# Twelve warm-up products in front of the Kcq products, and key transposes moved ahead of the first queries

## The chip, the cores and the metric

The kernel runs on one core of a Trainium2 chip. Its time is the device time of one execution in microseconds. Before the change it is 359.66 us, the median of 3 runs (359.18 to 360.46).

## The reference, cut to what matters

One layer: cross attention over a compressed context, then a mixture of eight experts of which a router picks three of seven beside a shared one. Inputs are 8 batches of 56 tokens (256 wide) and 1500 context rows (64 wide) for each batch.

```python
q_hk = (hidden_q @ Wq.T).reshape(b, s, H, K)
q_big = jnp.einsum('bshk,hkq->bshq', q_hk, w_kc_q)
kv_rope = kv_c * cos[None] + _rotate_half(kv_c) * sin[None]
q_r = jnp.einsum('bshq,hqr->bhsr', q_big, W_qr)
k_r = jnp.einsum('bld,hdr->bhlr', kv_rope, W_kr)
scores = jnp.einsum('bhsr,bhlr->bhsl', q_r, k_r)
attn = jax.nn.softmax(scores, axis=-1)
ctx_c = jnp.einsum('bhsl,bld->bhsd', attn, kv_rope)
...
```

The four weights W_kr, W_qr, w_kc_q and Wq do not depend on the tokens, so the kernel multiplies them together first, and takes the queries from the one folded matrix.

## The kernel before, in words

Each engine has its own written-out program, and semaphores order them. There is no planner: the order of the calls in each engine's program is the order of the work. Names and lines:

- **Fold of the weights** (PE). Heads go in 8 pairs p. Step 0 (L977) multiplies Wqr by Wkr, step 1 (L987) that by Kcq, four products of 128 columns a pair, two of them side by side in the two column halves of the array. Step 2 (L992) transposes, step 3 (`fold3`, L1013) multiplies by Wq, four pairs in each call, two products of 256 columns a pair, and step 4 (`fold4`, L1022) transposes again. After every step ACT and DVE copy the results from PSUM, even pairs on ACT and odd pairs on DVE (step 2 on ACT alone); `folded(s, p)` is PE's wait for such a copy. These copies are L477 on ACT (one helper line for all ACT copies) and L699 on DVE. Pair p works in bank p.
- **Warm-up** (`keep_warm`, L970): products of the identity with itself into bank 7, which nobody reads. WARM_UP is 9. It is called with 9 at the start, with 4 before PE waits for Kcq, and with 4 before `fold3(0)`.
- **Loads** (SP, one queue, in this order): Wkr, Wqr, x, Kcq, cosine and sine tables, keys of batch 0, Wq in four transfers (the first two are what `fold3(0)` waits for, the others `fold3(1)`), keys of batch 1. Then SP waits for the rope of batch 0 and copies it to V, loads Wo, and so on.
- **Keys of batch 0.** DVE applies the rope (L718 to L721), ACT makes the f16 high half (`k_hi`), POOL the low half (`low`, L406). PE transposes the 12 tiles in two calls `kt(0, 0, 0)` and `kt(0, 0, 1)` (L1063) into banks 6 and 7 (AUX). ACT copies the first six to K_both, DVE the other six (L819). `fold3(1)` writes banks 6 and 7 again, so it waits for both copies in front of pair 6.
- **First queries.** `q_two(half)` (L1032) makes the queries of batches 0 and 1 from four pairs of the folded matrix. `spread_two(half)` takes them out: on ACT two copies to Q_hi, one to a staging tile and one to another; on DVE two twin copies inside Q_hi (L811); POOL makes the low halves (`low_two`, L433, L435), and behind `low_two(0)` the rope of batch 1 (L395 to L400).
- **First row maxima.** `first_row(i)` is a product of 128 queries with 500 keys (L1075), which DVE reduces (L727). `q_rest(p)` (L1041) makes the queries of the other six batches between them.
- Then the loop over the batches begins: scores (L1228, L1229), exponentials on ACT (L617), values (L1100), sums on DVE and POOL. The experts (L1199, L1213) end the kernel.

The order on PE around the change:

```python
folded(0, PAIRS - 1)
keep_warm(WARM_UP // 2)
pe.wait_ge(in_kcq, 16)
...
fold3(0)
fold4(0)
q_two(0)
kt(0, 0, 0)
kt(0, 0, 1)
fold3(1)
first_row(0)
first_row(1)
fold4(1)
```

On ACT `spread_two(0)` stands in front of `kt(0, 0, 0)`, and on DVE `spread_two(0)` in front of the K_both copy.

Of the kernel before, what the change touches and what calls it, by code (L numbers as in the profile page):

```python
# [36 lines left out]
WARM_UP = 9  # L37
# [44 lines left out]
def fold_on_act(s, p):  # L82

    return s == 2 or p % 2 == 0


def folds_until(s, p):

    return sum(fold_on_act(*f) == fold_on_act(s, p) for f in FOLDS[:FOLDS.index((s, p)) + 1])
# [8 lines left out]
def build(nc, x, ctx, wqr, wkr, kcq, wq, kckv, wo, w_exp, gate_w, gate_b, biases, before, cos, sin, out):  # L98
    es = ExitStack()
    with es:  # L100
# [93 lines left out]
        def two(half):  # L194
            return TWO_BANKS[half][:, 0:HALF].rearrange("p (n b s) -> p n b s", n=PAIRS // 2, b=2)

        def rest(p):
            return REST_BANKS[p % 4][:, 0:REST * SEQ].rearrange("p (b s) -> p b s", b=REST)
# [276 lines left out]
        def _(act):  # L475
            def copy(to, of, **k):
                return nc.scalar.activation(to, of, ACT.Copy, **k)  # L477

            def k_hi(n, c):

                b = 2 * n + c
                act.wait_ge(rope_ready, b + 1)
                if c >= 1:
                    act.wait_ge(kt_made, 2 * b)
                copy(K_split[:, :, 0:DC], roped[:]).then_inc(k_hi_ready, 1)

            def kt(n, c, i):

                b = 2 * n + c
                act.wait_ge(kt_made, 2 * b + i + 1)  # L490
                of = AUX[i][:, :].bitcast(F16).rearrange("p (t k) -> p t k", k=128)[:, 0:6, 0:KP]
                copy(K_both[c % 2][:, 6 * i:6 * i + 6, :], of).then_inc(kt_ready, 1)
# [51 lines left out]
            def fold(s, p):  # L544

                act.wait_ge(fold_made, FOLDS.index((s, p)) + 1)
                to, of = fold_to[s](p)
                if len(to.shape) == 3:
                    of = of.rearrange("p (c n) -> p c n", c=2)
                copy(to, of).then_inc(fold_act, 1)  # L550

            def spread_two(half):

                act.wait_ge(two_made, half + 1)
                part = HALVES[half]
                part = slice(part[0], part[-1] + 1)
                for j in range(2):
                    copy(Qh[0:64, 0, j, part], two(half)[64 * j:64 * j + 64, :, 0], scale=QS).then_inc(q0_hi_ready, 1)
                copy(stage_two[:, part], two(half), scale=QS)
                copy(Sh[:, 1, part], two(half)[:, :, 1], scale=QS).then_inc(two_staged, 1)  # L560
# [18 lines left out]
            for half, part in enumerate(HALVES):  # L579
                for s in (3, 4):  # L580
                    for p in part[0::2]:
                        fold(s, p)
                spread_two(half)
                if half == 0:
                    kt(0, 0, 0)
            for p in range(PAIRS):
                act.wait_ge(q_made, p + 1)
                copy(stage_q[:, p], rest(p), scale=QS)
                copy(Sh[:, 2:, p], rest(p), scale=QS).then_inc(q_staged, 1)
                if p == 6:  # L590
                    k_hi(0, 1)
# [69 lines left out]
        def _(dve):  # L661
# [31 lines left out]
            def fold(s, p):  # L693

                dve.wait_ge(fold_made, FOLDS.index((s, p)) + 1)
                to, of = fold_to[s](p)
                if len(to.shape) == 3:
                    of = of.rearrange("p (c n) -> p c n", c=2)
                nc.vector.tensor_copy(to, of).then_inc(fold_dve, 1)  # L699
# [102 lines left out]
            def first_row(i):  # L802
                reduce_chunk(0, 0, i, MXQ * FIRST_ORDER[i // MXQ] + i % MXQ)

            def spread_two(half):

                part = HALVES[half]
                part = slice(part[0], part[-1] + 1)
                for j in range(2):
                    dve.wait_ge(q0_hi_ready, 2 * half + j + 1)  # L810
                    nc.vector.tensor_copy(Qh[64:128, 0, j, part], Qh[0:64, 0, j, part]).then_inc(q0_hi_twin, 1)  # L811

            x_flat = x_sb[:, :, :].rearrange("p i d -> p (i d)")
            for s in (3, 4):
                for p in HALVES[0][1::2]:
                    fold(s, p)
            spread_two(0)
            dve.wait_ge(kt_made, 2)
            nc.vector.tensor_copy(K_both[0][:, 6:12, :],  # L819
                                  AUX[1][:, :].bitcast(F16).rearrange("p (t k) -> p t k", k=128)[:, 0:6, 0:KP]).then_inc(kt_ready, 1)  # L820
            for i, s in ((0, 3), (2, 4)):
                for p in HALVES[1][1::2]:
                    fold(s, p)
                first_row(i)
                first_row(i + 1)
# [135 lines left out]
        def _(pe):  # L961
            def folded(s, p):

                pe.wait_ge(fold_act if fold_on_act(s, p) else fold_dve, folds_until(s, p))

            pe.wait_ge(consts_ready, 1)
            def keep_warm(times):

                for i in range(times):
                    nc.tensor.matmul(banks[7][:, 0:128], ident[:], ident[:], start=True, stop=True)  # L970
# [7 lines left out]
                                            Wkr[:, p, :], start=True, stop=True)  # L978
                last.then_inc(fold_made, 1)
            folded(0, PAIRS - 1)  # L980
            keep_warm(WARM_UP // 2)
            pe.wait_ge(in_kcq, 16)
            for p in range(PAIRS):
                folded(0, p)
# [18 lines left out]
            def fold3(half):  # L1003

                pe.wait_ge(in_wq[half], 32)
                for p in HALVES[half]:
                    folded(2, p)
                    if p < TT:
                        pe.wait_ge(xt_act, p + 1)
                    if p == 6:  # L1010
                        pe.wait_ge(kt_ready, 2)
                    for j in range(2):
                        last = nc.tensor.matmul(banks[p][64 * j:64 * j + 64, 0:DM], A2[:, p, 64 * j:64 * j + 64],  # L1013
                                                Wq[:, p + PAIRS * j, :], start=True, stop=True)
                    last.then_inc(fold_made, 1)

            def fold4(half):

                for p in HALVES[half]:
                    folded(3, p)  # L1020
                    for c in range(2):
                        last = nc.tensor.transpose(banks[p][:, 128 * c:128 * c + 128], A3T[:, p, 128 * c:128 * c + 128], ident[:])  # L1022
                    last.then_inc(fold_made, 1)

            def q_two(half):

                folded(4, 2 + half)
                for p in HALVES[half]:
                    folded(4, p)
                    for c in range(2):  # L1030
                        at = 2 * SEQ * (p % 4)
                        last = nc.tensor.matmul(TWO_BANKS[half][:, at:at + 2 * SEQ], A3[:, p, c, :], xnT[:, c, 0:2 * SEQ],  # L1032
                                                start=(c == 0), stop=(c == 1))
                last.then_inc(two_made, 1)
# [21 lines left out]
            def kt(n, c, i):  # L1056

                b = 2 * n + c
                if i == 0:
                    pe.wait_ge(k_lo_ready, b + 1)  # L1060
                for t in range(6 * i, 6 * i + 6):
                    to = AUX[t // 6][:, :].bitcast(F16)[:, 128 * (t % 6):128 * (t % 6) + KP]
                    last = nc.tensor.transpose(to, K_split[:, t, :], ident16[0:KP, 0:KP])  # L1063
                last.then_inc(kt_made, 1)
# [58 lines left out]
            def first_row(i):  # L1123

                if i == 0:
                    pe.wait_ge(q0_hi_twin, 2)
                if i == 2 * MXQ:
                    pe.wait_ge(q0_hi_twin, 4)
                max_chunk(0, 0, i, MXQ * FIRST_ORDER[i // MXQ] + i % MXQ)

            fold3(0)
            fold4(0)
            q_two(0)
            kt(0, 0, 0)
            kt(0, 0, 1)
            fold3(1)
            first_row(0)
            first_row(1)
# [202 lines left out]
```

## Time and profile before

| what | value |
|---|---|
| median of 3 runs | 359.66 us (359.18 to 360.46) |
| the profiled execution | 360.2 us |
| its span, first to last instruction | 358.4 us |
| mean granted clock of TensorE | 0.99 |
| PE busy | 337.0 us (94%) |
| DVE busy | 264.1 us (74%) |
| ACT busy | 193.4 us (54%) |
| POOL busy | 194.4 us (54%) |

Times inside the execution are counted from the start of the span. PE is the matrix engine's products, PEld its weight loads, DVE, ACT and POOL the other engines, SP the queue that issues the transfers. A float32 product stands in the trace as two records, so the 32 Kcq products are 64 records; a transpose is one. A name such as "bank<-W,G" says what is written from what; "L987" is the line in the kernel. The chain follows the work that ended last back from its end: each piece was released by the one in front of it. A full clock of 1.00 is 2.4 GHz, 0.50 is 1.2 GHz.

### The profile page before, as it was taken

How to read it: one execution, taken by the hardware profiler on the slowest of the kernel's cores; microseconds unless marked ns; L12 is line 12 of the kernel's file. 1: busy time of each engine (PE TensorE's matmuls, PEld its weight loads, DVE VectorE, ACT ScalarE, POOL GpSimd, SP SyncE). 2: the span in 40 equal slices, each digit the busy share in tenths (PEclk: the TensorE clock that was granted, in tenths of full speed). 3: DMA queues.
4: the chain of work that ended last, by engine and by line, in shares of the span. 5: the costliest groups of instructions: out<-in, count | busy, mean ns of one | idle time of the engine just before them, and what ended most of it. 6: DMA issues, size and time to landing. Idle time of an engine off the chain costs nothing.

```text
span 358.4 us, 6551 instructions
## 1 busy us (share of the span) xinstructions
PE 337.0 (94%) x2082; PEld 200.3 (56%) x2082; DVE 264.1 (74%) x462; ACT 193.4 (54%) x383; POOL 194.4 (54%) x161
## 2 busy tenths in 40 slices
PE   6698999999999999999999999989999998999996
PEld 6686644344334344444444445433336467999995
DVE  1454884699699799678979967978993578564864
ACT  2345455667558566554755754556766542445331
POOL 8205949664985987787498596744454510000000
PEclk9879999999999999999999999999999999999999
DMA  8998519941343525507225342550731600000000
GB/s 243 226 280 291 182 36 240 223 85 41 114 15 14 152 10 20 153 2 25 62 93 18 38 122 7 19 149 7 24 91 5 23 0 3 0 2 3 26 2 26
DMA packets 15083, 27.52 MB, mean 77 GB/s; under 512 B 4071, under 2 KB 10663, under 8 KB 14833
## 3 DMA queue, kind: packets, MB, share of 16 engines
q1 hardware_dynamic: 15056, 27.19, 39.8%
q8 instruction: 14, 0.23, 0.3%
q14 instruction: 13, 0.10, 0.1%
HBM read 17.99 MB, written 0.46 MB: 51 GB/s over the span
## 4 chain that ended last, share of the span: by engine, by line
PE 73%; DVE 16%; issue 4%; DMA 4%; ACT 2%; SPq 0%; DVEq 0%; ACTq 0%
PE bank L1100 19%; PE bank L1228 10%; PE bank L1075 8%; DVE mx_part L727 8%; PE bank L1199 8%; PE bank L1229 7%; PE bank L1213 5%; PE bank L1119 4%; DMA W<-in_kcq 4%; DVE G L753 3%; PE bank L987 2%; PE bank L1041 2%; PE bank L1109 1%; PE bank L1087 1%; PE bank L1032 1%
## 5 line engine op out<-in xcount | busy, mean ns | idle before, releaser
L420 POOL TENSOR_TENSOR G<-G 125x448 f32<-125x448 f32 x96 | 121.3, 1287 | 67.1 <-ACT G L617 67.1
L617 ACT ACTIVATE G<-bank 125x448 f32<-125x448 f32 x192 | 100.3, 545 | 79.5 <-PE bank L1229 77.0
L727 DVE TENSOR_REDUCE mx_part<-bank 128x1 f32<-128x500 f32 x168 | 105.6, 670 | 35.8 <-PE bank L1075 35.8
L1100 PE MATMUL bank<-G,V 125*64 125x448 f32 x384 | 82.8, 552 | 0.0
L1228 PE MATMUL bank<-Q_hi,K_both 128*125 128x448 f16 (+1 forms) x192 | 70.8, 369 | 1.6 <-ACT Q_lo L477 1.1
L1229 PE MATMUL bank<-Q_lo,K_hi 128*125 128x448 f16 (+1 forms) x192 | 67.7, 352 | 0.0
L1075 PE MATMUL bank<-K_both,Q_hi 128*128 128x500 f16 x168 | 59.7, 377 | 7.9 <-DVE mx_part L727 7.7
L753 DVE TENSOR_TENSOR G<-G 125x448 f32<-125x448 f32 x64 | 59.2, 945 | 4.7 <-ACT G L617 4.7
L1228 PEld LDWEIGHTS bank<-Q_hi,K_both 128*125 128x125 f16 x192 | 26.0, 135 | 39.1 <-issue 23.5
L1100 PEld LDWEIGHTS bank<-G,V 125*64 125x64 f32 x384 | 23.2, 136 | 35.3 <-issue 21.7
L1199 PE MATMUL bank<-kv,W 128*128 128x224 f16 x384 | 39.3, 259 | 0.0
L1199 PEld LDWEIGHTS bank<-kv,W 128*128 128x128 f16 x384 | 36.7, 98 | 1.7 <-issue 1.4
L1075 PEld LDWEIGHTS bank<-K_both,Q_hi 128*128 128x128 f16 (+1 forms) x168 | 16.2, 97 | 37.7 <-DVE mx_part L727 24.9
L1229 PEld LDWEIGHTS bank<-Q_lo,K_hi 128*125 128x125 f16 x192 | 26.1, 136 | 7.7
L406 POOL TENSOR_TENSOR K_split<-roped,K_split 125x768 f16<-125x768 f32 x8 | 14.7, 1832 | 19.7 <-ACT K_split L477 19.7
L1213 PE MATMUL bank<-W,kv 128*112 128x256 f16 x192 | 23.5, 273 | 1.5 <-DVE recip L790 1.1
L770 DVE SCALAR_TENSOR_TENSOR W<-G,W 128x512 f16<-128x512 f32 (+1 forms) x24 | 21.3, 891 | 2.6 <-ACT W L477 2.6
L477 ACT ACTIVATE G<-bank 128x128 f32<-128x128 f32 (+4 forms) x34 | 11.9, 378 | 19.1 <-PE bank L977 5.7
L1213 PEld LDWEIGHTS bank<-W,kv 128*112 128x112 f16 x192 | 20.9, 130 | 2.2 <-DVE recip L790 1.4
L477 ACT ACTIVATE kv<-kv 128x448 f16<-128x448 f32 x16 | 9.2, 577 | 20.6 <-DVE kv L933 12.1
L933 DVE SCALAR_TENSOR_TENSOR kv<-bank,kv 128x448 f32<-128x448 f32 x16 | 10.0, 624 | 13.6 <-ACT kv L647 13.2
L1119 PE MATMUL bank<-VF,ctxT 128*112 128x256 f32 x64 | 18.4, 387 | 0.0
(118 smaller groups left out, 351.2 us busy)
## 6 DMA issues: line engine op xcount, KB each, us to landing
G<-in_w_exp SPq DMA_DIRECT2D x8, 768.0 KB, 5.8
V<-roped SPq DMA_DIRECT2D x8, 336.0 KB
W<-in_wq SPq DMA_DIRECT2D x4, 512.0 KB, 16.8
W<-in_wo SPq DMA_DIRECT2D x1, 2048.0 KB, 8.3
kv<-in_ctx SPq DMA_DIRECT2D x1, 1680.0 KB
recip<-recip_row SPq DMA_DIRECT2D x14, 112.0 KB, 7.9
W<-in_kcq SPq DMA_DIRECT2D x1, 1536.0 KB, 13.3
K_hi<-K_both SPq DMA_DIRECT2D x8, 187.5 KB, 5.9
```

What stands on the lines that cost most here:

```text
L420: nc.gpsimd.tensor_tensor(to, a, Pr[:, (2 * t + j) % RING, :], ALU.add).then_inc(pool_added, 1)
L617: nc.scalar.activation(Pr[:, k % RING, :], ST[k % 3][0:KP, 0:HALF], ACT.Exp, scale=1.0 / QS)\
L727: nc.vector.tensor_reduce(mx_part[:, r, q:q + 1], MX[(c + i) % 2][:, 0:MXC], X_AXIS, ALU.max).then_inc(mx_read, 1)
L753: nc.vector.tensor_tensor(to, a, Pr[:, (2 * t + j) % RING, :], ALU.add).then_inc(dve_added, 1)
L770: nc.vector.scalar_tensor_tensor(W_lo_flat[:, at], raw_w[:, i * part:(i + 1) * part], WS, W_hi_flat[:, at], ALU.mult, ALU.subtract).then_i ...
L1075: nc.tensor.matmul(MX[(c + i) % 2][:, 0:MXC], Q_hi[:, bass.ds(b * ROWS + 128 * r, 128)], K_both[c % 2][:, 4 * q:4 * q + 4, :].rearrange("p ...
L1100: last = nc.tensor.matmul(PV[64 * j:64 * j + 64, 0:HALF], V[c % 2][:, t, :], Pr[:, (2 * t + j) % RING, :], start=(t == 0), stop=(t == KT_N ...
L1119: last = nc.tensor.matmul(AUX[1][0:TP, 0:DM], ctxT[:, p, :], VF[:, p, :], start=(p == 0), stop=(p == PAIRS - 1))
L1199: last = nc.tensor.matmul(banks[2 * (u % UPS) + w][:, 2 * TP * h:2 * TP * (h + 1)], W[:, e, o:o + 128], X[:, c, at], start=(n == 0), stop= ...
L1213: last = nc.tensor.matmul(out_bank(u)[0:TP, DM * i:DM * i + DM], X[u % 2][:, c, TP * i:TP * i + TP], W[:, e, o:o + DM], start=(n == 0), st ...
L1228: nc.tensor.matmul(ST[k % 3][0:KP, 0:HALF], K_both[c % 2][:, t, :], Q_hi[:, rows], start=True, stop=False)
L1229: nc.tensor.matmul(ST[k % 3][0:KP, 0:HALF], K_hi1[c % 2][:, t, :], Q_lo[:, rows], start=False, stop=True)\
```

## The change

The call of `keep_warm` in front of the wait for Kcq makes 12 products instead of 4. On PE the two calls of `kt` for batch 0 move from behind `q_two(0)` to in front of it, with two waits of their own for the copies of step 2 that emptied banks 6 and 7. On ACT the copy of the first six key tiles moves in front of `spread_two(0)`, on DVE the copy of the other six too. No operation is added but the eight products, and none is removed.

```diff
@@ ACT @@
                     for p in part[0::2]:
                         fold(s, p)
-                spread_two(half)
                 if half == 0:
                     kt(0, 0, 0)
+                spread_two(half)
@@ DVE @@
-            spread_two(0)
             dve.wait_ge(kt_made, 2)
             nc.vector.tensor_copy(K_both[0][:, 6:12, :],
                                   AUX[1][:, :].bitcast(F16).rearrange("p (t k) -> p t k", k=128)[:, 0:6, 0:KP]).then_inc(kt_ready, 1)
+            spread_two(0)
@@ PE @@
             folded(0, PAIRS - 1)
-            keep_warm(WARM_UP // 2)
+            keep_warm(WARM_UP + 3)
             pe.wait_ge(in_kcq, 16)
@@ PE @@
             fold3(0)
             fold4(0)
-            q_two(0)
+            folded(2, 6)
+            folded(2, 7)
             kt(0, 0, 0)
             kt(0, 0, 1)
+            q_two(0)
             fold3(1)
             first_row(0)
```

## Rows read from the trace of the kernel before

**Rows 1.** The page: the chain's shares of the span, by line

```profile
PE bank L1100 19%; PE bank L1228 10%; PE bank L1075 8%; DVE mx_part L727 8%; PE bank L1199 8%; PE bank L1229 7%; PE bank L1213 5%; PE bank L1119 4%; DMA W<-in_kcq 4%; DVE G L753 3%; PE bank L987 2%; PE bank L1041 2%; PE bank L1109 1%; PE bank L1087 1%; PE bank L1032 1%
```

**Rows 2.** The chain in order of time, 0 to 60: start us, us, what

```profile
2.15 13.34 DMA W<-in_kcq
15.54 7.01 PE bank L987 x64
22.55 1.02 PE bank L992 x8
23.57 0.77 PE bank L997 x8
24.36 1.16 PE bank L970 x8
25.52 1.88 PE bank L1013 x16
...
41.93 1.13 PE bank L1041 x4
```

**Rows 3.** Windows: PE, PEld, DVE, ACT, POOL busy, then PEclk, DMA share, GB/s

```profile
13.50:15.50 2.00, 0.00 (x0) 0.00 (x0) 0.30 (x3) 1.49 (x2) 0.00 (x0) 1.00 0.99 238
15.50:22.25 6.75, 6.71 (x64) 6.69 (x64) 2.25 (x8) 1.11 (x4) 0.00 (x0) 0.50 1.07 291
22.50:25.50 3.00, 2.98 (x28) 2.65 (x26) 2.86 (x5) 2.47 (x12) 0.00 (x0) 1.00 1.08 320
```

**Rows 4.** Timeline of PE, 11 to 36: start us, us, what, idle before

```profile
11.95 1.16 PE L970 MATMUL bank<-ident 128*128 128x128 f32 x8 [0.51 <-DVE G L699]
...
28.68 2.04 PE L1032 MATMUL bank<-xnT,G 128*128 128x112 f32 x16 [0.26 <-ACT G L477]
30.55 0.82 PE L1063 MATMUL bank<-ident,K_split 125*128 125x125 f16 x12
...
33.13 1.08 PE L1013 MATMUL bank<-W,G 128*64 128x256 f32 x8 [0.74 <-ACT K_both L477]
```

**Rows 5.** Timeline of SP, 6 to 15: the second and third, and the fourth Wq transfer

```profile
5.86 8.39 SPq L276 DMA_DIRECT2D W<-in_wq  x2
...
14.29 2.17 SPq L276 DMA_DIRECT2D W<-in_wq  x1
```

**Rows 6.** DMA issues, second and fourth Wq transfer: KB, us to landing

```profile
W<-in_wq SPq DMA_DIRECT2D x1, 512.0 KB, 17.7
...
W<-in_wq SPq DMA_DIRECT2D x1, 512.0 KB, 12.7
```

**Rows 7.** Timeline of all engines, 22 to 29: rope and low half of the keys

```profile
22.81 0.95 DVE L718 TENSOR_TENSOR roped<-kv,cs 125x768 f32<-125x768 f32 x1
...
24.73 0.96 DVE L721 TENSOR_TENSOR roped<-roped,rot 125x768 f32<-125x768 f32 x1
...
26.72 1.65 POOL L406 TENSOR_TENSOR K_split<-roped,K_split 125x768 f16<-125x768 f32 x1 [15.17 <-ACT K_split L477]
```

**Rows 8.** Timeline of ACT and DVE, 30 to 35

```profile
30.75 0.73 ACT L477 ACTIVATE Q_hi<-bank 64x224 f16<-64x224 f32 x2 [2.13 <-PE bank L1032]
31.14 0.21 DVE L811 COPY Q_hi<-Q_hi 64x224 f16<-64x224 f16 x1 [2.25 <-ACT Q_hi L477]
...
32.19 0.80 ACT L477 ACTIVATE K_both<-bank 128x750 f16<-128x750 f16 x1
...
34.25 0.42 DVE L699 COPY G<-bank 128x256 f32<-128x256 f32 x1 [1.39 <-PE bank L1013]
```

**Rows 9.** Timeline of POOL, DVE and PE, 36 to 42

```profile
36.16 1.00 POOL L397 TENSOR_TENSOR rot<-kv,cs 125x384 f32<-125x384 f32 x1
...
38.19 1.80 POOL L400 TENSOR_TENSOR roped<-roped,rot 125x768 f32<-125x768 f32 x1
38.48 1.59 DVE L811 COPY Q_hi<-Q_hi 64x224 f16<-64x224 f16 x1 [0.80 <-ACT Q_hi L477]
...
41.05 0.88 PE L1075 MATMUL bank<-K_both,Q_hi 128*128 128x500 f16 x2 [0.31 <-DVE mx_part L727]
```

## The prediction, made before the change was run

> **What bounds the kernel now.** I read the page's chain first: over the whole span it lies mostly on PE, in the loop over the batches (L1100, L1228, L1075), and the change touches none of that loop. Only two small entries of that line belong to the place of the change, the transfer of Kcq and the Kcq products L987 [rows 1]. So the question is how much earlier the loop can begin. The chain in order of time shows the way to it: the end of the Kcq transfer at 2.15 + 13.34 = 15.49, the Kcq products at once after it for 7.01 us, then transposes, a warm-up, the Wq products L1013, and so on without a gap, until the query products L1041 run in a steady rhythm from 41.93 [rows 2]. PE sets the time in this stretch, and what releases PE earlier moves the start of the loop.
>
> The windows then show why L987 takes 7.01 us. PE does nothing from 13.50 to 15.50, the granted clock is still 1.00 there, and through all the Kcq products it is 0.50 (1.2 GHz); from 22.50 on it is 1.00 again (2.4 GHz) [rows 3]. The products run at half the clock, after a wait.
>
> **The change, step by step.**
>
> Warm-up. In front of the wait PE now issues 12 products instead of 4. The four start at 11.95 [rows 4] and a like group later occupies 1.16 us of the chain [rows 2], 0.29 us each. Twelve are 3.48 us: 11.95 to 15.43, against 15.49 for Kcq. They fill the wait and end just ahead of the data. They read a constant and write a bank that is already emptied, so they cost nothing but this time; if Kcq came earlier in some execution, or a product took 0.01 us more, a tenth of a microsecond would show. With PE busy until 15.43 I take it that the clock stays at 1.00.
>
> Then L987 at the full clock. Exactly half would be 3.5 us. L1013 is the nearest row: the same pairing of two halves of the array, 64-column weights, eight products of 256 columns, 2,048 columns in 1.88 us [rows 2]; L987's 32 products of 128 are 4,096 columns, 3.76 us. From the other side, short products with a weight load each may pace it: the 12 key transposes take 0.82 us, 0.068 each [rows 4], and 64 records of that are 4.4 us. The far end is 7.0, no gain. I take 3.76 because L1013 is the same form: L987 ends at 19.30, and PE comes through the transposes and the warm-up (1.02 + 0.77 + 1.16 from [rows 2]) at about 22.25.
>
> What is late next: Wq. L1013 needs the first two Wq transfers. The second is issued at 5.86 [rows 5] and lands 17.7 us later, at 23.56 [rows 6], whatever PE does. So PE will wait some 1.3 us there, and of the 3.25 us won only 25.52 - 23.56 = 1.96 remain; I take **1.9**, as the first weights are loaded after a wait. L987 could take 5 us and this term would be the same.
>
> The other work in front of that point: the rope on DVE starts at 22.81, right after the last Kcq copies, and ends at 24.73 + 0.96 = 25.69 [rows 7]. It moves with L987, but needs the keys of batch 0, which were queued ahead of Wq; the first Wq transfer is over before 23.56, so they are too. If they came just then, the low half of the keys (POOL, 26.72 + 1.65 = 28.37 now [rows 7]) would come little earlier than now and the moved transposes would wait under 2 us for it; I count nothing, since the transfers of this queue land in the order of their issue [rows 5, 6] and the keys stand two ahead.
>
> The moved transposes. From here I give times on the clock of the trace before; 1.9 comes off all of them. Before, PE did q_two(0) at 28.68, the 12 key transposes at 30.55, the first half of fold3(1) behind them, and then stood 0.74 us until 33.13, because its second half overwrites the banks that hold the transposed keys and ACT copied these only after its four query copies, at 32.19 [rows 4, 8]. Now the transposes come behind fold4(0), into a gap of 0.26 us in which PE waited for the folded copies [rows 4]. They take 0.82 us with the tail of the last one, some 0.6 to the start of what follows, of which the gap covers all but 0.3 (0.56 at most): q_two(0) starts at 28.95 instead of 28.68. That is the price. ACT then copies keys in a hole of 2.13 us and DVE in one of 2.25 us that both had until the queries came [rows 8]; ACT's copy of 0.80 us and DVE's like one disappear there. Were the holes filled, they would cost just that. The new waits for the folds (2,6) and (2,7) stand long released: the warm-up in front of fold3(0) already waits for the later one. Nothing on SP moves; its copy of the keys waits for both halves and is released earlier.
>
> After q_two(0) (1.87 us to its successor, 28.68 to 30.55) fold3(1) follows at 30.83 and runs through without the stall: 1.95 us to its last result, as the first fold3 (1.88 and the tail). DVE's copy of fold (3,7), which the chain passes at 34.25 [rows 8], comes at 32.8. Behind it stand DVE's first maxima, the other folds and q_two(1) in an unbroken row, so they move by the same **1.4**. Its lower end is the stall alone less the highest price, 0.74 - 0.56 = 0.2; its upper end 1.5, with no price.
>
> A place where this could be lost or doubled: the twin copies. DVE copies query halves (L811) in 0.21 us when POOL is idle [rows 8], but the one at 38.48 took 1.59, to the end of POOL's L400, which had begun at 38.19 and lasted 1.80 [rows 9]. PE waited behind it for DVE's maxima, 0.31 us at 41.05 [rows 9] and about as much again inside that pair of products. With the change DVE comes there at 38.48 - 1.4 = 37.1, while POOL is later by the 0.3 of q_two(0): L397 then runs from 36.4 to 37.4 and L398 until 38.4 (both about 1.0 [rows 9]). The first copy would get in at 37.4, the second at 37.4 or, if L398 passes it, at 38.4; the first maxima then end 1.4 us earlier than before or better, and PE, which comes from q_two(1) with the same shift, has no new wait. If the second copy also misses the gap before L400 it ends at 40.4, and about 0.25 us is lost to before instead of 1.4 won. Or both get in at 37.4 and PE's waits vanish too, some 0.6 more. I take 1.4. The Trainium skill (SBUF — State Buffer, "Who interferes with whom") calls the port pair that DVE and POOL share an exclusive lock, held for a whole instruction by the one that began first; the row of 1.59 us agrees. By that rule taken strictly the sum would be 1.65 where POOL begins L400 before the second copy, and 3.3 otherwise.
>
> The rest moves as a block: Wq's second half lands at 14.29 + 12.7 = 27.0 [rows 5, 6], before fold3(1) at 30.83 - 1.9 = 28.9; everything that is loaded later is issued by events that move too.
>
> **Sum.** 1.9 + 1.4 = 3.3 us. The profiled execution took 360.2 us, 0.5 above the median of the three runs; 360.2 - 3.3 = 356.9 by its own time, and 359.66 - 3.3 = **356.4** by the median. About 0.3% (1.1 us) is what a measurement of this kernel can tell from no change.
>
> **The rivals.**
> - The warm-up does not hold the clock, and it falls at 15.5 all the same: L987 stays at 7 us, and only the transposes bring their 1.4, 358.3. For it: low clock cannot be seen while PE is idle, so what precisely made it fall is not in the trace. Against it: PE was idle before that fall and there is no fall in any busy stretch. 0.10.
> - The second twin copy falls behind L400: 1.9 - 0.25 = 1.65, 358.0. For it: the 1.59 of L811; DVE's arrival is a few tenths from POOL's boundaries. Against it: L400 starts only after the end of L398, which leaves DVE a turn. 0.13.
> - Both copies get in early: 3.3 + 0.6 = 3.9, 355.8. For and against it stands the same: a few tenths decide. 0.10.
> - Slower: the new wait for Wq, 22.25 to 23.56, takes the clock down in its turn. Low clock lasted from 15.5 to beyond 22.25 at steady PE work [rows 3], so some 6.8 us at half speed, 3.4 lost, in the stretch of fold3(0), transposes and q_two(0), which are all on the chain; the moved transposes then cost 0.7 more in front of q_two(0) than at full clock. 3.3 - 3.4 - 0.7 = -0.8: 360.5. It decides when the low stretch covers more than some 5 us of PE's work. For it: a wait of 2 us did it before. Against it: this wait is half as long with work on both sides, and the stall of 0.74 at 33.13 did nothing. 0.06.
>
> **How the numbers follow.** The forecast keeps 0.61. Its own spread is about 0.8 us, from the price of the transposes and the arrival of Wq. The range reaches to the two smaller gains above and to the larger one below: 355.3 to 358.5. Faster by over 0.3% means under 358.6: nearly all of the forecast, the larger gain, and some two thirds of the two smaller gains, 0.82. Within 0.3%: the rest of these and a bit of the last rival, 0.12. Slower: 0.06.
>
> **What would show it.** Right: granted clock 1.00 through 15.5 to 22; L987 in 3.5 to 4.4 us; PE then idle until 23.5 with Wq as releaser; the stall by ACT's K_both copy gone, the key copies in the holes before the query copies; L1041's rhythm from about 38.6. Wrong: L987 at 7 us with clock 0.50; a clock of 0.50 after 23.5; a key transpose that waits for POOL; a twin copy of over 1.5 us that ends with L400; or a loop that begins 3.3 us earlier and yet ends where it did.

## The result, and the profile after

The changed kernel takes 356.15 us, the median of 6 runs (356.01 to 356.64), against 359.66 of six runs before (358.42 to 360.46): a ratio of 0.9908 (95% interval 0.9883 to 0.9934; the same stands in brackets behind every ratio below), 3.5 us less. The forecast was 356.4, faster. The profiled execution took 356.23 us with a span of 354.4, 4.0 less than the 358.4 before.

The page of the changed kernel: PE's busy time, the clock by slices, and the chain by line. From L1133 on its line numbers are two higher, so L1230 is the L1228 of [rows 1].

```profile
PE 335.2 (95%) x2098; PEld 199.3 (56%) x2098; DVE 263.9 (74%) x462; ACT 193.4 (55%) x383; POOL 194.4 (55%) x161
...
PEclk9999999999999999999999999999999999999999
...
PE bank L1100 19%; PE bank L1230 10%; PE bank L1075 8%; DVE mx_part L727 8%; PE bank L1201 8%; PE bank L1231 7%; PE bank L1215 5%; DMA W<-in_wq 5%; PE bank L1119 4%; DVE G L753 3%; PE bank L1041 2%; PE bank L1109 1%; PE bank L1063 1%; PE bank L1087 1%; PE bank L1013 1%
```

The loop's shares are those of [rows 1]. At the head of the chain Wq has taken the place of Kcq, and the Kcq products L987 are gone from the line. PE's busy time fell by only 1.8 us, although L987 became 3.3 shorter, since eight products were added: busy time doesn't tell what was won, the chain does.

The windows that answer to [rows 3] (busy time of PE, PEld, DVE, ACT, POOL, then granted clock, DMA share, GB/s):

```profile
13.50:15.00 1.50, 1.50 (x15) 1.38 (x13) 0.47 (x5) 0.94 (x2) 0.00 (x0) 1.00 0.96 242
15.50:18.75 3.25, 3.25 (x62) 3.13 (x58) 1.83 (x7) 1.14 (x5) 0.00 (x0) 1.00 1.05 258
23.25:25.50 2.25, 2.24 (x19) 1.42 (x20) 0.67 (x2) 0.99 (x3) 1.65 (x1) 1.00 1.09 308
```

PE works where it stood idle, and the Kcq products run at 1.00 instead of 0.50. PE's timeline of the same stretch, against [rows 4] (start, us, what, idle before):

```profile
12.13 2.94 PE L970 MATMUL bank<-ident 128*128 128x128 f32 x24 [0.51 <-DVE G L699]
15.16 3.71 PE L987 MATMUL bank<-W,G 96*64 96x128 f32 x64
...
20.69 1.16 PE L970 MATMUL bank<-ident 128*128 128x128 f32 x8
...
23.26 1.95 PE L1013 MATMUL bank<-W,G 128*64 128x256 f32 x16 [1.41 <-DMA W<-in_wq]
...
26.07 0.82 PE L1063 MATMUL bank<-ident,K_split 125*128 125x125 f16 x12
26.73 1.99 PE L1032 MATMUL bank<-xnT,G 128*128 128x112 f32 x16
28.65 1.95 PE L1013 MATMUL bank<-W,G 128*64 128x256 f32 x16
```

L987 takes 3.71 us instead of 7.01. Behind two groups of transposes and the warm-up PE then waits 1.41 for Wq, and the second `fold3` runs in one piece: the 0.74 behind ACT's copy of the keys has gone. The chain in order of time shows what remains of that, against [rows 2]:

```profile
5.96 17.25 DMA W<-in_wq
...
23.26 1.95 PE bank L1013 x16
...
30.64 0.42 DVE G L699
...
34.87 0.37 DVE Q_hi L811
...
35.25 0.94 DVE Q_hi L811
...
37.93 1.13 PE bank L1041 x4
```

`fold3(0)` starts at 23.26 instead of 25.52, 2.26 earlier. DVE's copy of fold (3,7) starts at 30.64 instead of 34.25, 3.61 earlier, so 1.35 came in between. The rhythm of L1041 begins at 37.93 instead of 41.93, 4.00 earlier, so 0.39 more. The span is shorter by the same 4.0: behind this place everything moved as a block.

### The profile page after: what moved, and what is told of

Its sections match the earlier page's. It is cut to its first block, busy times and chain, and to the rows that moved or that the text cites. A ratio compares the mean times of both kernels' runs of the same rounds, so it can differ in the third digit from the quotient of the medians.

```text
span 354.4 us, 6584 instructions
## 1 busy us (share of the span) xinstructions
PE 335.2 (95%) x2098; PEld 199.3 (56%) x2098; DVE 263.9 (74%) x462; ACT 193.4 (55%) x383; POOL 194.4 (55%) x161
## 4 chain that ended last, share of the span: by engine, by line
PE 71%; DVE 16%; DMA 5%; issue 4%; ACT 1%; SPq 1%; DVEq 0%; ACTq 0%
PE bank L1100 19%; PE bank L1230 10%; PE bank L1075 8%; DVE mx_part L727 8%; PE bank L1201 8%; PE bank L1231 7%; PE bank L1215 5%; DMA W<-in_wq 5%; PE bank L1119 4%; DVE G L753 3%; PE bank L1041 2%; PE bank L1109 1%; PE bank L1063 1%; PE bank L1087 1%; PE bank L1013 1%
## 5 line engine op out<-in xcount | busy, mean ns | idle before, releaser
L1230 PE MATMUL bank<-Q_hi,K_both 128*125 128x448 f16 (+1 forms) x192 | 70.8, 369 | 1.6 <-ACT Q_lo L477 0.9
L1230 PEld LDWEIGHTS bank<-Q_hi,K_both 128*125 128x125 f16 x192 | 26.0, 136 | 39.0 <-issue 22.7
L406 POOL TENSOR_TENSOR K_split<-roped,K_split 125x768 f16<-125x768 f32 x8 | 14.7, 1833 | 15.7 <-ACT K_split L477 15.7
```

The costliest lines, as they stand in the source:

```text
L1230: nc.tensor.matmul(ST[k % 3][0:KP, 0:HALF], K_both[c % 2][:, t, :], Q_hi[:, rows], start=True, stop=False)
```

## The experiments

Each run stands beside runs of the kernel before on the same chip. One observation is needed to read them all. The mean granted clock of single executions of before isn't one value; of 70 that ran beside the experiments (one of 1154.2 us is left out):

| mean clock | executions | median, us | range |
|---|---|---|---|
| 0.986 | 2 | 361.6 | 361.5 to 361.7 |
| 0.990 | 50 | 359.60 | 358.93 to 360.64 |
| 0.995 | 14 | 358.39 | 357.62 to 358.92 |
| 1.000 | 4 | 357.53 | 357.37 to 357.93 |

The profile of before, with 6.75 us at half clock [rows 3], has 0.99; two profiles below with about 3 us at half clock (e5, e12) have 0.994 and 0.995. A mean of 0.997 to 0.999 is counted as no fall: in the profiles of the change (0.999) and of e7 (0.998) the clock is 0.50 only at the very end, behind 353 us, where PE has no work left. So the table counts how often and, as far as these profiles show, for how long the clock fell: at all in 66 of 70.

**The two parts, each alone.** e1_warm_only is the kernel before with the twelve products:

```diff
-            keep_warm(WARM_UP // 2)
+            keep_warm(WARM_UP + 3)
             pe.wait_ge(in_kcq, 16)
```

> The twelve products alone, with the order of before. Theory (two terms that add up): the Kcq products take 3.7 us at a granted clock of 1.00, PE then waits some 1.4 us for Wq, and the gain is that of the first term alone, 1.9 to 2.3 us: 357.4 to 357.8 against 359.66, with the stall of 0.74 us in front of the second half of fold3(1) still there. Rival (the order brings it all, the clock was no cost): no change, 359.7. Second rival (without the new order the gain is lost in the stall): under 1 us.

e2_order_only is the changed kernel with four products again:

```diff
-            keep_warm(WARM_UP + 3)
+            keep_warm(WARM_UP // 2)
             pe.wait_ge(in_kcq, 16)
```

> The new order alone, with four products in front of the Kcq wait. Theory: the Kcq products stay at 7.0 us with a granted clock of 0.50, the stall of 0.74 us is gone, DVE's copy of fold (3,7) comes 1.3 us earlier than before and the time is 358.3 (1.3 to 1.4 less). Rival: the new order needs the earlier rope, the moved key transposes wait for POOL's low half, which ends at 28.4, and the gain is under 0.5 us.

e1 took 358.08 us (357.56 to 360.0), ratio 0.9974 [0.9955, 0.9994]; its ten executions without a fall have a median of 358.00, two at 0.995 took 359.6 and 360.0. e2 took 357.53 (355.98 to 358.47), 0.9941 [0.9915, 0.9968], in two groups: five at 0.993 to 0.995 with 356.60, six at 0.990 or below with 358.13.

PE's timeline of e1:

```profile
16.25 3.71 PE L987 MATMUL bank<-W,G 96*64 96x128 f32 x64 [1.46 <-DMA W<-in_kcq]
...
23.82 1.95 PE L1013 MATMUL bank<-W,G 128*64 128x256 f32 x16 [0.89 <-DMA W<-in_wq]
29.67 1.08 PE L1013 MATMUL bank<-W,G 128*64 128x256 f32 x8
31.50 1.08 PE L1013 MATMUL bank<-W,G 128*64 128x256 f32 x8 [0.74 <-ACT K_both L477]
...
40.15 1.29 PE L1041 MATMUL bank<-xnT,G 128*128 128x336 f32 x4
```

PE's timeline of e2:

```profile
15.06 6.66 PE L987 MATMUL bank<-W,G 96*64 96x128 f32 x64 [2.54 <-DMA W<-in_kcq]
...
24.62 1.95 PE L1013 MATMUL bank<-W,G 128*64 128x256 f32 x16
30.26 1.95 PE L1013 MATMUL bank<-W,G 128*64 128x256 f32 x16
...
39.38 1.29 PE L1041 MATMUL bank<-xnT,G 128*128 128x336 f32 x4
```

Each shows one half of the effect. e1 has L987 at the full clock and the old stall; e2 has the slow L987, which fills the time until Wq, and no stall. From `fold3(0)` to the second group of L1041 e1 needs 40.15 - 23.82 = 16.33 us, e2 39.38 - 24.62 = 14.76, the whole change 37.77 - 23.26 = 14.51 by the same timeline. The terms add to within some 0.4 us: at equal clock the order brings 359.60 - 358.13 = 1.5 us (before to e2, both 0.990) or 358.00 - 356.15 = 1.85 (e1 to the whole change, both full). The warm-up brings 359.60 - 358.00 = 1.6 in the medians of these groups; within before itself, the executions without a fall are 359.60 - 357.53 = 2.1 faster than those at 0.990. e1 missed its forecast of 357.4 to 357.8: in its profile Wq landed at 23.77 (6.44 + 17.33 by its chain) instead of the 23.56 of before, which leaves `fold3(0)` 1.63 earlier, where at least 1.9 was expected. In e2 no key transpose waits for POOL, as its rival had it.

**How many products.** e3_warm_16 and e11_warm_24 change only the count, to 16 and 24:

```diff
-            keep_warm(WARM_UP + 3)
+            keep_warm(WARM_UP + 7)
```

> Sixteen products instead of twelve. They take 0.98 us more (0.245 each in the changed kernel) and end after Kcq, near 16.1, so the Kcq products start 0.9 us later. Theory (Wq is the next bound, with 1.4 us of slack): PE's wait for Wq shrinks from 1.4 to about 0.5 us, fold3(0) starts where it did, and the time is that of the changed kernel within 0.2 us, 356.0 to 356.4. Rival (the end of the Kcq products sets the time): 0.9 us more, 357.1.

> Twenty-four products instead of twelve: they run 2.94 us longer, to between 16.5 and 18.0. Theory (1.4 us of slack in front of Wq absorb the first part, then the end of the Kcq products sets the time): between 0 and 1.5 us more than with sixteen, median 356.6 to 357.4, no fall of the clock. Rival (PE's work ahead of Wq has more slack, as the copies and the rope bound it): no change, 356.3.

e3 took 356.34 us (356.04 to 356.9), 0.9926 [0.9899, 0.9953], like the twelve; e11 357.06 (356.39 to 357.76), 0.9949 [0.9931, 0.9968]. PE's timeline of e11:

```profile
11.47 5.62 PE L970 MATMUL bank<-ident 128*128 128x128 f32 x48 [0.51 <-DVE G L699]
17.02 3.71 PE L987 MATMUL bank<-W,G 96*64 96x128 f32 x64
...
23.64 1.95 PE L1013 MATMUL bank<-W,G 128*64 128x256 f32 x16
...
26.85 0.82 PE L1063 MATMUL bank<-ident,K_split 125*128 125x125 f16 x12 [0.23 <-ACT G L477]
```

The wait for Wq has vanished, and `fold3(0)` starts 0.38 later than with twelve: the slack in front of Wq is what pays for surplus warm-up, 1.41 us of it, and what goes beyond lies on the path. Another 0.40 comes between the two `fold3` (29.43 - 23.64 = 5.79 us instead of 5.39). The rope on DVE comes later with L987, so ACT makes the high half of the keys at 24.06, in front of its copies of the fold, where the change has it at 22.64, in the wait for Wq; the key transposes wait 0.23 for such a copy. Together that is most of e11's 0.9.

**The wait for Wq.** e4_bare_wait leaves out the four products in front of `fold3(0)`, so that PE stands idle longer; e8_wait_filled makes them eight. The edit of e4:

```diff
-            keep_warm(WARM_UP // 2)
             def fold3(half):
```

> The changed kernel without the four products in front of fold3(0): PE's wait for Wq grows from 1.4 to about 2.6 us, as long as the wait for Kcq was before. Theory (an idle stretch of this length takes the clock down, whatever the data): granted clock 0.50 from about 23.3 for some 6.8 us, fold3(0) 3.9 us instead of 1.95, and 2 to 3.4 us more, 358.2 to 359.6. Rival (the clock fell before only because little was on PE ahead of that wait, and here work stands ahead of it): no fall, and the time of the changed kernel, 356.2.

> The changed kernel with eight products in front of fold3(0) instead of four: they fill 1.0 of the 1.4 us in which PE waits for Wq. Theory (that wait is too short to take the clock down, and idle time there is free): no change, 356.0 to 356.4, granted clock 1.00 in every execution. Rival (the clock falls there in some executions of the changed kernel): a lower median and a narrower spread than the changed kernel.

e4 took 357.6 us (356.33 to 359.71), 0.9964 [0.994, 0.9989]: six executions without a fall (0.997 to 1.0) with 356.67, six with a fall, 358.14 to 359.71. Its profile is one of the first six, 2.82 us of idleness and no fall. So e4 couldn't tell whether the others fell at Wq or, with a late Kcq, at the old place. e12_bare_wait_16 is e4 with sixteen products in front of Kcq, which close the old place:

```diff
-            keep_warm(WARM_UP + 3)
+            keep_warm(WARM_UP + 7)
...
-            keep_warm(WARM_UP // 2)
             def fold3(half):
```

> No products in front of fold3(0), as in the kernel with the bare wait, but sixteen in front of Kcq, with which the clock never fell in 24 executions (sixteen or more). So what falls now falls in the wait for Wq, 1.7 to 2.9 us of idle PE. Theory (that wait alone takes the clock down in part of the executions): 3 to 6 of 12 at a mean clock of 0.990 to 0.995, about 2 us above the others, the others at 356.3. Rival (the falls with the bare wait all came from the wait for Kcq): none or one, median 356.3.

It took 357.95 us (357.74 to 358.5), 0.996 [0.9946, 0.9974], and all five executions have 0.993 to 0.995. (The 24 executions of its expectation leave out the six of e3.) Its windows (columns as above):

```profile
14.75:18.00 3.25, 3.25 (x57) 3.13 (x57) 1.09 (x5) 0.88 (x4) 0.00 (x0) 1.00 1.05 269
23.25:24.50 1.25, 1.25 (x12) 1.03 (x14) 0.15 (x1) 0.38 (x1) 1.25 (x1) 1.00 1.12 341
25.00:27.75 2.75, 2.75 (x17) 2.13 (x14) 1.03 (x3) 0.96 (x3) 0.00 (x0) 0.50 1.14 279
28.25:30.00 1.75, 1.75 (x19) 1.75 (x17) 0.55 (x1) 0.72 (x1) 0.00 (x0) 1.00 1.01 387
```

And its timeline of PE:

```profile
23.23 2.41 PE L1012 MATMUL bank<-W,G 128*64 128x256 f32 x16 [2.57 <-DMA W<-in_wq]
...
30.23 1.95 PE L1012 MATMUL bank<-W,G 128*64 128x256 f32 x16
```

The clock is 1.00 over the Kcq products and for more than a microsecond of `fold3(0)`, and then 0.50: a fall that belongs to the wait for Wq alone. From one `fold3` to the next are 7.00 us instead of 5.39, so it costs 1.61; the medians say 357.95 - 356.15 = 1.8. This is the rival "slower" with its place right, at a longer wait than the change has. e8 took 356.31 (355.69 to 360.07), 0.9929 [0.9903, 0.9954]; its nine executions without a fall have 356.28. Filling the remaining wait gains nothing.

**The twin copies.** e5_rope_later lets POOL make the second low half of the queries before the rope of batch 1, so that no long POOL instruction lies beside the twin copies:

```diff
-                    pool.wait_ge(rope_ready, 2)
+                    pool.wait_ge(q1_lo_staged, 1)
...
+            low_two(1)
...
-            low_two(1)
```

> POOL makes the second group of low halves before the rope of batch 1, so no long POOL instruction runs when DVE makes its twin copies. Theory (DVE's copy waits for POOL's instruction): both twin copies take 0.21 us instead of 0.37 and 0.94, the first maxima behind them begin 0.7 us earlier, PE's waits before and inside the pair of products at 37.05 vanish (0.6 to 0.7 us), and the time is 355.5. The later rope still ends before ACT needs it. Rival (PE is the bound there and the copy is hidden): same time, 356.2. Second rival: the later rope delays the low half of batch 1 and the loop begins later, 356.5 or more.

It took 356.09 us (355.67 to 357.75), 0.9895 [0.9872, 0.9917]: not measurably less than the change. DVE's timeline of e5:

```profile
36.37 0.21 DVE L811 COPY Q_hi<-Q_hi 64x224 f16<-64x224 f16 x1 [0.80 <-ACT Q_hi L477]
36.75 0.21 DVE L811 COPY Q_hi<-Q_hi 64x224 f16<-64x224 f16 x1 [0.17 <-ACT Q_hi L477]
...
50.29 0.52 DVE L736 TENSOR_SCALAR mx<-mx 128x7 f16<-128x7 f32 x1
```

POOL's timeline of e5, beside the last of these:

```profile
49.97 3.16 POOL L439 TENSOR_TENSOR W<-G,W 128x336 f16<-128x336 f32 x4
```

DVE's timeline of the change itself:

```profile
34.87 1.32 DVE L811 COPY Q_hi<-Q_hi 64x224 f16<-64x224 f16 x2 [0.80 <-ACT Q_hi L477]
...
49.16 0.19 DVE L736 TENSOR_SCALAR mx<-mx 128x7 f16<-128x7 f32 x1
```

The two copies shrink from 1.32 together to 0.21 each. From the first group of L1041 to the second PE needs 38.89 - 36.21 = 2.68 us instead of 37.77 - 34.71 = 3.06, so 0.38 is won. But POOL's work that was put off now lies beside L736, which ends with the first of four POOL instructions of 0.79 us and takes 0.52 instead of 0.19; from that group of L1041 to the first scores (L1230) it is 52.05 - 38.89 = 13.16 us instead of 50.59 - 37.77 = 12.82. What was won at one place is paid back at the next, and e5 misses its forecast of 355.5.

e9_best joins e5 with sixteen products, and e10_best_low_later also holds the POOL work back until L736 is done:

```diff
+            pool.wait_ge(mx16_ready, 1)
```

> The changed kernel with sixteen products and the rope of batch 1 behind the second group of low halves. Theory (Kcq lands between 14.7 and 17.0, so twelve products sometimes end 2 us too early, and sixteen cover nearly all of that; the twin copies are free, but DVE's L736 can then meet POOL): granted clock 0.998 or more in every execution, median 355.7 to 356.0, spread under 1.2 us, no execution over 357. Rival (the falls of the clock after twelve products have another cause than the wait for Kcq): one execution in six still over 357.

> As the kernel with sixteen products and the later rope, and POOL waits for DVE's f16 maxima before its last four low halves, so that no POOL instruction runs when DVE makes them (L736, 0.53 us against 0.20 before). Theory (what the free twin copies won, 0.4 us, was given back there, 0.3 us): the loop begins 0.3 us earlier, 355.4 to 355.6. Rival (the last low halves are then late for the exponentials of batch 0, or POOL's later work is): the same as without that wait, or 0.3 to 0.6 us more.

e9 took 356.06 (355.77 to 356.98) and e10 356.06 (355.91 to 356.09), both 0.993 [0.9905, 0.9954]. In e10 L736 (now L737) is short again, at 48.97 for 0.17 us where e9 has 49.13 and 0.54. In its profile the way from `fold3(0)` to the first scores is 0.39 shorter than in the change (50.38 - 23.44 = 26.94 us instead of 50.59 - 23.26 = 27.33), so what the twin copies won is kept there; but `fold3(0)` began 0.18 later, since Wq landed later in this execution, and the medians, 356.06 and 356.15, don't tell the two kernels apart. No version is measurably better than the change.

**The transfer of Wq.** With L987 off the path, Wq sets `fold3(0)`. e6_wq_quarters loads Wq in eight transfers instead of four and waits for two pairs at a time; e7_both is e6 with the edit of e5:

```diff
-        in_wq = [sem(f"in_wq_{half}") for half in ("first", "second")]
+        in_wq = [sem(f"in_wq_{quarter}") for quarter in range(4)]
...
+                    if p % 2 == 0:
+                        pe.wait_ge(in_wq[p // 2], 32)
```

> Wq in eight transfers of two heads instead of four of four, and fold3 waits pair by pair. Theory (the landing of Wq bounds fold3(0)): its first two pairs start when PE is free, near 21.9, the other two when the fourth small transfer lands near 23.2; fold3(0) ends 0.9 us earlier, of which up to 0.3 are lost on the low half of the keys, which ends at 25.3: 355.3 to 355.7. Rival (the transfers land no earlier in parts, or the rope and k_hi on ACT, at 22.64, hold the folds up): under 0.3 us, 356.0 to 356.3.

> Both of the last two edits. Theory (two separate waits in a row): the gains add, 1.2 to 1.6 us, 354.6 to 355.0. Rival: the earlier fold3 moves DVE's twin copies to another place against POOL, so that the second edit has less to remove, and the sum falls short by half a microsecond, 355.3.

They took 356.21 (355.69 to 360.12), 0.9905 [0.9879, 0.993], and 356.0 (354.91 to 357.18), 0.9892 [0.9864, 0.992]. PE's timeline of e7:

```profile
22.50 1.08 PE L1014 MATMUL bank<-W,G 128*64 128x256 f32 x8 [0.51 <-DMA W<-in_wq]
24.01 1.08 PE L1014 MATMUL bank<-W,G 128*64 128x256 f32 x8 [0.42 <-DMA W<-in_wq]
```

The first two pairs begin 0.76 earlier than in the change, but the other two are awaited until 7.25 + 16.71 = 23.96 by e7's chain, where the undivided half was there at 23.21. In this execution the smaller pieces didn't bring the end of the half forward, and the medians show no gain; neither run reached its forecast (355.3 to 355.7, and 354.6 to 355.0).

**When twelve are too few.** The profile of e6 caught an execution in which Kcq came late; its PE timeline:

```profile
10.91 2.94 PE L970 MATMUL bank<-ident 128*128 128x128 f32 x24 [0.51 <-DVE G L699]
17.01 6.91 PE L987 MATMUL bank<-W,G 96*64 96x128 f32 x64 [3.15 <-DMA W<-in_kcq]
```

That of e5:

```profile
11.06 2.94 PE L970 MATMUL bank<-ident 128*128 128x128 f32 x24 [0.51 <-DVE G L699]
16.23 5.38 PE L987 MATMUL bank<-W,G 96*64 96x128 f32 x64 [2.23 <-DMA W<-in_kcq]
```

Here the twelve products begin a microsecond earlier than in the profile of the change, Kcq lands one or two later, and PE is idle for 3.15 and 2.23 us; L987 then runs at half clock wholly or in part. These executions took 360.12 and 357.75 us. Over the kernels that keep a warm-up before `fold3(0)`, sorted by the count before Kcq, the clock fell in 9 of 50 executions with twelve products (0 of 6 of the change, 2 of 12 of e1, 3 of 12 of e8, 4 of 20 of e5 to e7) and in 0 of 30 with sixteen or twenty-four (e3, e9, e10, e11). The cause is shown in the two profiles; that the other seven have the same one is argued from the counts. The counts have a weakness: 24 of the 30 ran on a chip on which twelve were never run, and on the one chip with both it is 2 of 12 (e1) against 0 of 6 (e3). Sixteen cost nothing that is measured and are likely the safer number, but not a sure one: they last 3.84 us instead of 2.94, so they would have left some 2.25 us of the 3.15 in e6's row (an estimate), as much as the 2.23 that came with a fall in e5.

## Why the prediction was right

**The warm-up.** Right in mechanism: in all six executions of the change twelve products hold the clock, and in the profile L987 takes 3.71 us (3.76 was reckoned from L1013). The products were priced too high: they take 2.94 us, not 3.48. The step that failed is the division of one row of 1.16 us by four; sixteen take 3.84 in e3's trace, so each further product costs (3.84 - 1.16) / 12 = 0.22, and the rest of the 1.16 is the beginning and end of a group. It didn't matter in this profile, where the products began at 12.13 and ended at 15.07, just before the data. The sentence that they "fill the wait and end just ahead of the data" was read from one execution, and is what fails in others: the start moves between 10.63 (e8) and 12.13, the landing between some 14.7 and 17.0.

**Wq is late next.** Right: a wait of 1.41 us for 1.3, released by Wq. `fold3(0)` came 2.26 earlier for 1.9, because Wq landed at 23.21 instead of 23.56 in this execution. e1 shows the term by itself, and there it is 1.63 (`fold3(0)` at 23.82 instead of 25.45 by the same timeline): its size moves with the landing of Wq. That L987's speed can give no more shows in e3, where L987 began at 14.76, 0.40 before that of the change, and PE waited 1.70 us and had `fold3(0)` at 23.14, only 0.12 earlier.

**The moved transposes.** Right: 1.35 for 1.4, with the stall gone. The price came out too: from `fold3(0)` to `q_two(0)` it is 26.73 - 23.26 = 3.47 us instead of 28.68 - 25.45 = 3.23 by the same timeline, 0.24 for the 0.27 that was reckoned. The copies of the keys went into the holes of [rows 8], as ACT's timeline of the change shows, with 1.36 us of the hole still left (DVE's copy, taken to be like ACT's 0.80, needs 0.55):

```profile
26.60 0.80 ACT L477 ACTIVATE K_both<-bank 128x750 f16<-128x750 f16 x1 [0.17 <-PE bank L1063]
...
28.76 0.73 ACT L477 ACTIVATE Q_hi<-bank 64x224 f16<-64x224 f32 x2 [1.36 <-PE bank L1032]
```

**The twin copies.** The forecast had the first copy get in at the end of L397 and the second there or at the end of L398; it was the latter. POOL's timeline of the change:

```profile
34.17 0.99 POOL L397 TENSOR_TENSOR rot<-kv,cs 125x384 f32<-125x384 f32 x1
35.13 0.98 POOL L398 TENSOR_TENSOR rot<-kv,cs 125x384 f32<-125x384 f32 x1
36.19 1.80 POOL L400 TENSOR_TENSOR roped<-roped,rot 125x768 f32<-125x768 f32 x1
```

The copies end at 34.87 + 0.37 = 35.24 and 35.25 + 0.94 = 36.19, a tenth behind the ends of L397 (35.16) and L398 (36.11), and L400 starts only then. The forecast counted no gain from this; it was 0.39, since before the first copy had waited out L400 (1.59 us, [rows 9]) and the two took 1.72 us, which are now 1.32. DVE's timeline of before:

```profile
38.48 1.72 DVE L811 COPY Q_hi<-Q_hi 64x224 f16<-64x224 f16 x2 [0.80 <-ACT Q_hi L477]
```

This term was put at nothing; the prediction had it that PE would get no new wait, and not that part of the old ones would go.

**The sum.** The profile gives 2.26 + 1.35 + 0.39 = 4.0 against 3.3: 0.35 of the excess is the landing of Wq, which varies, and 0.39 the twin copies. The medians differ by 3.5; the profiled execution of before was 0.5 above its median. That the forecast of 356.4 came within 0.3 us is in part luck: one term was missing, and another moves by a few tenths from one execution to the next. What the prediction left out altogether is that the median of before is a mixture: in 4 of 70 executions there was no fall to remove, and in 14 it seems half as long. The profiled execution happened to be of the commonest kind, so its working held for the median; that was luck too.

**The rivals.** That the clock falls anyway is refuted for the change by L987's 3.71, but with a late Kcq it does fall behind twelve products (6.91 in e6). Its argument that a low clock can't be seen while PE is idle doesn't hold: in e6 and e2 the windows show it (see the end). That the second copy falls behind L400 is refuted by POOL's timeline. That both get in early took an edit of POOL (e5) and shows in no median. The slower one is real as a mechanism (e12) and didn't set in at 1.41 us; where it did, in e12, about 3 us at half clock cost 1.6 to 1.8, and not 3.4 for 6.8 us, on which the price was built.

## What to carry to other kernels

Where an engine's clock falls over a wait, read the windows at its two ends, fill the wait with harmless products, and set their number by the latest arrival seen in several executions, not by one profile: the surplus is free as long as the next wait can take it and no other engine's work moves into a worse place with it (e11). Then look for what lands next, because that wait, and not the doubled speed, says how much is won. And before moving work of POOL off a DVE copy, look what DVE does where it is moved to.

## What the runs showed of the hardware that was not expected

- The same idleness doesn't always bring a fall. The wait for Kcq, 2.42 us in the profile of before, came with a fall in 66 of 70 executions and not in four; 2.82 us before Wq brought none in e4's profile, 2.57 did in e12's; of the waits of 1.70 us (e3, before Wq) or less none in a profile brought one. The Trainium skill (TensorE: Matmul & The Clock Gate, "What's actually happening") says that the chip's watch on activity is free-running and isn't reset when a kernel starts. That agrees with this spread; no run here shows it by itself.
- A fall needn't come at the end of the wait. In e12 PE had worked for over a microsecond at 1.00 (23.25 to 24.50) before the clock was 0.50. In e6 and e2 it came inside the wait: e6's granted clock is 1.00 from 16.50 to 16.75 and then 0.50, while PE does nothing until 17.01, and e2's is 0.50 from 14.35 on, while PE waits until 15.06. The part of the low stretch that lies over idleness costs nothing: e2's clock is 1.00 again from 21.25 on, before L987 ends, which took 6.66 us there and 7.01 in before. e6's windows (columns as above):

```profile
16.80:17.00 0.20, 0.00 (x0) 0.00 (x0) 0.00 (x0) 0.00 (x0) 0.00 (x0) 0.50 0.92 246
17.00:23.50 6.50, 6.49 (x62) 6.49 (x64) 2.25 (x8) 1.03 (x4) 0.00 (x0) 0.50 1.09 290
```

- DVE's L736, seven numbers for each partition, took 0.52 (e5) and 0.54 us (e9) beside POOL, and 0.17 (e10) and 0.19 (the change) without it. Until then only DVE's copies had been seen to wait for POOL here.
- Kcq lands 12.6 to 14.8 us after its issue from one execution to the next (e8's list of transfers and e6's chain). That spread of 2.2 us is more than the whole wait for Wq, 1.41.
